# Regrouping the second phase of a fused macaron layer: query chunks with feed-forward blocks, output blocks alone

**Profiler page.** One profiled execution on the slowest core, in us unless ns is written; L12 is line 12 of the kernel. 1 busy time (PEld: TensorE's weight loads), 2 busy tenths in 40 slices (PEclk: granted clock), 3 DMA queues, 4 the chain that ended last, 5 costly groups with the idle time before them and its releaser, 6 DMA issues.

```text
span 1664.2 us, 25252 instructions; the slowest of 8 cores (1655.0 to 1664.2 us)
## 1 busy us (share of the span) xinstructions
PE 1508.5 (91%) x7936; PEld 718.8 (43%) x7936; DVE 1159.8 (70%) x1874; ACT 980.8 (59%) x1263; POOL 321.6 (19%) x544
## 2 busy tenths in 40 slices
PE   3948699999999999999998899998899999899986
PEld 1424354454455445444443344444444444444433
DVE  0146677777777777777446778778777877877776
ACT  0324455555565565555557777766777776677742
POOL 3023222222222222222000011111111111111110
PEclk9989899999999999999999999999999999999988
DMA  9845333333332333331273033322333332223212
GB/s 154 207 70 143 99 114 127 127 127 127 127 108 95 127 127 103 108 119 53 102 196 108 14 114 127 126 74 93 113 115 114 127 127 76 96 108 115 89 64 89
DMA packets 35490, 185.16 MB, mean 111 GB/s; under 512 B 3360, under 2 KB 3360, under 8 KB 27168
## 3 DMA queue, kind: packets, MB, share of 16 engines
q1 hardware_dynamic: 27744, 168.88, 28.9%
q0 software_dynamic: 7616, 14.68, 5.9%
HBM read 114.34 MB, written 83.89 MB: 119 GB/s over the span
## 4 chain that ended last, share of the span: by engine, by line
PE 65%; ACT 14%; issue 9%; DVE 7%; DMA 3%; DVEq 2%; POOL 1%; ACTq 0%; POOLq 0%; SPq 0%
PE pp L276 35%; PE pp L269 25%; PE psT L282 4%; ACT rr L509 4%; ACT er L501 3%; ACT rr L502 2%; DVE tr L678 2%; DMA W<-A 2%; ACT tr L538 2%; DVEq L567 1%; DVE tr L697 1%; ACT rr L515 1%; DVE vb L666 1%; ACT L538 1%; DMA xr<-x 1%
## 5 line engine op out<-in xcount | busy, mean ns | idle before, releaser
L276 PE MATMUL pp<-u2f,W 128*128 128x512 bf16 x3072 | 696.7, 381 | 12.1 <-DVE tr L678 8.2
L269 PE MATMUL pp<-Mb,uf 128*128 128x512 bf16 x2048 | 470.2, 384 | 47.5 <-ACT uf L441 42.0
L276 PEld LDWEIGHTS pp<-u2f,W 128*128 128x128 bf16 x3072 | 295.0, 98 | 341.6 <-issue 20.1
L269 PEld LDWEIGHTS pp<-Mb,uf 128*128 128x128 bf16 x2048 | 201.4, 99 | 295.6 <-issue 61.7
L449 ACT ACTIVATE tr<-tr 128x1024 f32<-128x1024 f32 x64 | 67.7, 1057 | 337.6 <-DVE tr L591 337.6
L269 PE MATMUL pp<-W,vb 128*128 128x512 bf16 x1024 | 246.1, 396 | 14.4 <-DVE tr L697 12.9
L201 POOL TENSOR_SCALAR rs<-mv 128x1 f32<-128x1 f32 x128 | 43.5, 340 | 799.6 <-DVE mv L568 799.6
L565 DVE BATCH_NORM_STATS2 bst<-xr 128x6 f32<-128x512 f32 x192 | 131.7, 686 | 57.1 <-DMA xr<-x 55.4
L269 PEld LDWEIGHTS pp<-W,vb 128*128 128x128 bf16 x1024 | 102.6, 102 | 146.3 <-issue 41.2
L282 PE MATMUL psT<-ibf,u 128*128 128x128 bf16 x1536 | 119.1, 222 | 44.9 <-DVE uf L673 44.9
L608 DVE SCALAR_TENSOR_TENSOR er<-er,rr 128x512 f32<-128x512 f32 x128 | 88.1, 689 | 80.7 <-ACT rr L474 80.5
(11 more groups left out here) (49 smaller groups left out, 1562.5 us busy)
## 6 DMA issues: line engine op xcount, KB each, us to landing
xr<-x SPq DMA_DIRECT2D x16, 2048.0 KB, 12.6
y1sp<-xr SPq DMA_DIRECT2D x16, 2048.0 KB, 6.4
xr<-y1sp SPq DMA_DIRECT2D x16, 2048.0 KB, 10.2
out<-xr SPq DMA_DIRECT2D x64, 512.0 KB, 2.6
u2sp<-u2f SPq DMA_DIRECT2D x16, 1024.0 KB, 5.7
u2f<-u2sp SPq DMA_DIRECT2D x16, 1024.0 KB, 12.2
W<-A POOLq DMA_DIRECT2D x16, 256.0 KB, 29.5
W<-Wt POOLq DMA_DIRECT2D x8, 256.0 KB, 17.7
```

What stands on the lines that cost most here:

```text
L269: ins = t.matmul(out=pair[:, 512 * h: 512 * h + 512], lhsT=lhs[:, lcols(c): lcols(c) + 128], rhs=rhs[:, D * c + 512 * h: D * c + 512 * h + ...
L276: ins = t.matmul(out=bank, lhsT=w[:, D * d + 128 * c: D * d + 128 * c + 128], rhs=fm[:, TILE * d: TILE * d + TILE], start=(d == 0), stop=( ...
```

**Timings so far.**

| | before |
|---|---|
| time, median of 3 runs (lowest to highest) | 1666.65 us (1666.26 to 1666.87) |
| span of the profiled execution, slowest core | 1664.2 us |
| spans of the 8 cores | 1655.0 to 1664.2 us |
| busy, share of the span: TensorE / VectorE / ScalarE / GpSimd | 91% / 70% / 59% / 19% |
| the same in 1050 to 1150 us (phase two): TensorE / VectorE / ScalarE, us of 100 | 91.97 / 78.58 / 72.15 |
| the same in 300 to 400 us (phase one) | 100.00 / 77.69 / 56.91 |
| sixteen matmuls, start to next start in a full row (1160.55 to 1164.01) | 3.46 us |
| eight transposes, start to next start (1160.11 to 1160.55) | 0.44 us |

**Computes.**

```python
def ffn(x):                                   # tanh(x @ W @ A1 @ A2 + bias)
    return jnp.tanh(x @ W @ A1 @ A2 + bias)
def attn(x):                                  # per sequence: sums over s
    Q, K, v = fmap(x @ Wq + bq), fmap(x @ Wk + bk), x @ Wv + bv
    KV, Ksum = jnp.sum(K * v, axis=1), jnp.sum(K, axis=1)
    V = Q * KV[:, None, :] * (1.0 / (Q * Ksum[:, None, :] + 1e-06))
    return gelu(V @ Wo + bo)
x = x + 0.5 * ffn(_layernorm(x))
x = x + attn(_layernorm(x))
x = x + 0.5 * ffn(_layernorm(x))
```

**Change tried.** Within round k, TensorE now runs the query chunks of tile k with the transposes and feed-forward blocks of tile k-1 between them, and then the four output blocks of tile k alone; after the last round the feed-forward blocks of the last tile follow by themselves. Query chunks use four banks instead of six. The feed-forward result goes to four new buffers `Tf`, which lie in the weight buffer `W2` (unused in phase two), and ScalarE takes its tanh after the query stage, beside gelu, so that one table serves both. VectorE's list is laid out to match; `between` places its side work in the query stage. GpSimd and the DMA queues keep their programs. The diff, cut to its core:

```diff
+    Tf = [W2.bitcast(F32)[:, D * i: D * i + D] for i in range(4)]
...
-    QBANK = [PP[0][:, 0:512], PP[0][:, 512:1024], PP[1][:, 0:512], PP[1][:, 512:1024],
-             PP[2][:, 0:512], PP[2][:, 512:1024], PP[0][:, 0:512], PP[0][:, 512:1024]]
-    OPAIR = [PP[1], PP[0], PP[2], PP[1]]
-    FPAIR = [PP[2], PP[1], PP[0], PP[2]]
+    QBANK = [PP[0][:, 0:512], PP[0][:, 512:1024], PP[1][:, 0:512], PP[1][:, 512:1024]]
+    OPAIR = [PP[1], PP[2], PP[0], PP[1]]
+    FPAIR = [PP[2], PP[2], PP[2], PP[0]]
...
         def q_chunk(k, c):
             if c == 0:
                 t.wait_ge(s_u2ld[k % 2], 16 * (k // 2 + 1))
-            q_bank_free(k, c)
-            chunk_matmul(QBANK[c], W3, c, U2F[k % 2]).then_inc(p_q, 1)
+            if c >= 4:
+                t.wait_ge(a_q, 8 * k + c - 3)
+            elif k >= 1:
+                t.wait_ge(v_bo, 4 * (k - 1) + (3 if c < 2 else 4))
+            elif c < 2:
+                t.wait_ge(v_b1, NB)
+            else:
+                t.wait_ge(a_kr, 8 * NT - 1)
+                t.wait_ge(v_kv, 8 * NT - 1)
+            chunk_matmul(QBANK[c % 4], W3, c, U2F[k % 2]).then_inc(p_q, 1)
...
         def o_block(k, q):
             if q == 0:
-                t.wait_ge(v_V, 8 * (k + 1))
                 if k == 0:
                     t.wait_ge(s_wo, 16)
-                if k + 1 < NT:
-                    t.wait_ge(a_q, 8 * (k + 1) + 4)
+                t.wait_ge(a_q, 8 * (k + 1))
+            elif q == 1:
+                if k == 0:
+                    t.wait_ge(a_kr, 8 * NT)
+                    t.wait_ge(v_kv, 8 * NT)
                 else:
-                    t.wait_ge(v_bo, 4 * k)
-            elif q == 1:
-                if k + 1 < NT:
-                    t.wait_ge(a_q, 8 * (k + 2))
-                else:
-                    t.wait_ge(v_bf, 4 * (k - 2) + 3)
-            elif k == 0:
-                if q == 2:
-                    t.wait_ge(a_q, 14)
-                else:
-                    t.wait_ge(v_bo, 1)
+                    t.wait_ge(v_bf, 4 * (k - 1) + 3)
+            elif q == 2:
+                if k >= 1:
+                    t.wait_ge(v_bf, 4 * k)
             else:
-                t.wait_ge(v_bf, 4 * (k - 1) + q - 1)
-            block_matmul(OPAIR[q], Vb[k % 2], lambda c: TILE * c + 128 * q, W1).then_inc(p_o, 1)
+                t.wait_ge(v_bo, 4 * k + 1)
+            for h in range(2):
+                for c in range(NCH):
+                    if q == 0 and h == 0:
+                        t.wait_ge(v_V, 8 * k + c + 1)
+                    ins = t.matmul(out=OPAIR[q][:, 512 * h: 512 * h + 512],
+                                   lhsT=Vb[k % 2][:, TILE * c + 128 * q: TILE * c + 128 * q + 128],
+                                   rhs=W1[:, D * c + 512 * h: D * c + 512 * h + 512],
+                                   start=(c == 0), stop=(c == NCH - 1))
+            ins.then_inc(p_o, 1)
 
         def ffn2(k, q):
             b = 4 * k + q
             if q == 0:
-                if k + 2 < NT:
-                    t.wait_ge(a_q, 8 * (k + 2) + 6)
-                else:
-                    t.wait_ge(v_bf, 4 * k)
+                t.wait_ge(v_bo, 4 * k + 2)
+            elif q < 3:
+                t.wait_ge(v_bf, b)
             elif k + 1 < NT:
-                t.wait_ge(v_bo, 4 * (k + 1) + q)
-            elif q == 1:
-                t.wait_ge(v_bo, NB)
-            elif q == 2:
-                t.wait_ge(v_bf, 4 * (k - 1) + 3)
+                t.wait_ge(a_q, 8 * (k + 1) + 6)
             else:
-                t.wait_ge(v_bf, 4 * k + 1)
+                t.wait_ge(v_bo, 4 * k + 3)
             t.wait_ge(v_t3, b + 1)
             block_matmul(FPAIR[q], UF[b % 4], lambda c: 128 * c, Mb).then_inc(p_f2, 1)
...
-        for c in range(NCH):
-            q_chunk(0, c)
-        for k in range(NT + 1):
+        for k in range(NT):
+            b = 4 * (k - 1)
+            q_chunk(k, 0)
+            if k >= 1:
+                u3_transpose(b)
+            q_chunk(k, 1)
+            if k >= 1:
+                ffn2(k - 1, 0)
+            q_chunk(k, 2)
+            if k >= 1:
+                u3_transpose(b + 1)
+            q_chunk(k, 3)
+            q_chunk(k, 4)
+            if k >= 1:
+                ffn2(k - 1, 1)
+            q_chunk(k, 5)
+            if k >= 1:
+                u3_transpose(b + 2)
+            q_chunk(k, 6)
+            if k >= 1:
+                u3_transpose(b + 3)
+            q_chunk(k, 7)
+            if k >= 1:
+                ffn2(k - 1, 2)
+                ffn2(k - 1, 3)
             for q in range(4):
-                if k + 1 < NT:
-                    q_chunk(k + 1, 2 * q)
-                    q_chunk(k + 1, 2 * q + 1)
-                if k >= 1:
-                    u3_transpose(4 * (k - 1) + q)
-            for q in range(4):
-                if k < NT:
-                    o_block(k, q)
-                if k >= 1:
-                    ffn2(k - 1, q)
+                o_block(k, q)
+        for q in range(4):
+            u3_transpose(NB - 4 + q)
+            if q >= 1:
+                ffn2(NT - 1, q - 1)
+        ffn2(NT - 1, 3)
...
-        def q_stage(k, late):
+        def gelu(k, q):
+            b = 4 * k + q
+            a.wait_ge(v_bo, b + 1)
+            a.activation(out=Tr[b % 4], in_=Tr[b % 4], func=AF.Gelu_apprx_tanh).then_inc(a_g, 1)
+
+        def tanh2(k, q):
+            b = 4 * k + q
+            a.wait_ge(v_bf, b + 1)
+            a.activation(out=Tf[q], in_=Tf[q], func=AF.Tanh).then_inc(a_th2, 1)
+
+        for k in range(NT):
             for c in range(NCH + 2):
                 if c < NCH:
                     q_out(k, c)
-                if c == 1 and late is not None:
-                    norm3(late)
                 if 1 <= c <= NCH:
                     den_ln(k, c - 1)
                 if c >= 2:
                     den_inv(k, c - 2)
-
-        def gelu(k, q):
-            b = 4 * k + q
-            a.wait_ge(v_bo, b + 1)
-            a.activation(out=Tr[2 * (b % 2)], in_=Tr[2 * (b % 2)], func=AF.Gelu_apprx_tanh).then_inc(a_g, 1)
-
-        def tanh2(k, q):
-            b = 4 * k + q
-            a.wait_ge(v_bf, b + 1)
-            a.activation(out=Tr[2 * (b % 2) + 1], in_=Tr[2 * (b % 2) + 1], func=AF.Tanh).then_inc(a_th2, 1)
-
-        q_stage(0, None)
-        for k in range(NT + 1):
-            if k + 1 < NT:
-                q_stage(k + 1, 4 * k - 1 if k >= 1 else None)
-            elif k >= 1:
-                norm3(4 * k - 1)
-            for q in range(4):
-                if k < NT:
-                    gelu(k, q)
-                    if q >= 1:
-                        norm3(4 * k + q - 1)
-                if k >= 1:
-                    tanh2(k - 1, q)
+                if k >= 1 and c in (0, 2, 4):
+                    norm3(4 * (k - 1) + 1 + c // 2)
+            if k >= 1:
+                tanh2(k - 1, 0)
+                tanh2(k - 1, 1)
+                tanh2(k - 1, 2)
+            gelu(k, 0)
+            if k >= 1:
+                tanh2(k - 1, 3)
+            gelu(k, 1)
+            norm3(4 * k)
+            gelu(k, 2)
+            gelu(k, 3)
+        for q in range(1, 4):
+            norm3(4 * (NT - 1) + q)
+        for q in range(4):
+            tanh2(NT - 1, q)
...
+            v.tensor_tensor(out=Tf[q], in0=FPAIR[q], in1=BF, op=ALU.add).then_inc(v_bf, 1)
...
-        def q_stage(k, t3):
+        def between(k, c):
+            b = 4 * (k - 1)
+            if c == 0:
+                stats3(b + 3)
+            elif c == 1:
+                if k >= 2:
+                    resid3(b - 1)
+            elif c == 2:
+                bias_f(k - 1, 0)
+            elif c == 3:
+                u3_out(b + 1)
+            elif c == 5:
+                bias_f(k - 1, 1)
+                u3_out(b + 2)
+            elif c == 6:
+                u3_out(b + 3)
+            elif c == 7:
+                bias_f(k - 1, 2)
+
+        for k in range(NT):
             for c in range(NCH + 2):
                 if c < NCH:
                     q_feature(k, c)
                 if c >= 2:
                     attend(k, c - 2)
-                if t3 is not None and c % 2 == 1 and c < NCH:
-                    u3_out(t3 + c // 2)
-
-        q_stage(0, None)
-        for k in range(NT + 1):
-            if k >= 2:
-                resid3(4 * (k - 2) + 3)
-            if k + 1 < NT:
-                q_stage(k + 1, 4 * (k - 1) if k >= 1 else None)
-            else:
-                for q in range(4):
-                    u3_out(4 * (k - 1) + q)
-            for q in range(4):
-                if k < NT:
-                    bias_o(k, q)
-                if k >= 1 and q >= 1:
-                    resid3(4 * (k - 1) + q - 1)
-                if k < NT:
-                    resid2(k, q)
                 if k >= 1:
-                    bias_f(k - 1, q)
-                if k < NT:
-                    stats3(4 * k + q)
+                    between(k, c)
+            if k >= 1:
+                bias_f(k - 1, 3)
```

(46 more changed lines are left out.)

**Effect.** The kernel now needs 1.8% more time.

| | before | after |
|---|---|---|
| time, median (same chip, taken in turns) | 1666.45 us | 1695.71 us |
| ratio to before, 95% interval | 1 | 1.0177 (1.016 to 1.0194) |
| span of the profiled execution, slowest core | 1664.2 us | 1692.8 us |
| mean granted TensorE clock, 8 cores | 0.970 to 0.975 | 0.953 to 0.961 |
| one ordinary tile of phase two | 48.39 us | 51.20 us |

The changed kernel is 29.3 us slower. One of its four runs fell in a slower state of the chip (1882.59 us); the ratio leaves that run out, and without it the median is 1694.59 us.

A forecast was written before the change was run, and what follows sets the result against it. TensorE's work plus its waits for VectorE set a 47.7 us tile; from 893, fifteen tiles reach 1608.5, and about 28 more gives 1637 in the profile. With 2.4 as a time and 13 for the clock: 1652 us, range 1634 to 1670.

The forecast's parts named there:

- Bounds and waits: Ordinary phase-two tile: about 43 us of TensorE matmuls and transposes, no arithmetic removed; the rest of 48.39 us is waiting.
- the old second group of waits: Two TensorE waits of about 1.1 us among output and feed-forward blocks; should vanish, since output blocks run alone.
- The new waits: Query stage: about 3.6 us ahead of the second feed-forward block for VectorE's copy, another 0.9 us at the third.
- The tile without the clock: Ordinary phase-two tile in the new order, with durations of before: about 47.7 us against 48.39 us.
- The clock: TensorE in most phase-two tiles: a longer stall lowers the clock, costing about 1 us a tile, 13 in all.
- The prediction's path to a slower time: Low clock in every tile plus one more 1 us wait on VectorE: about 1676 us; slower had chance 0.16.
- Where the loss lands: Slow TensorE blocks in phase two: their low-clock loss was added to the kernel's time, 13 us in all.
- The two ends of the phase: Tile 0's output blocks run from near 880 to near 893; the last feed-forward blocks take about 28 us, against 60.
- The sum: Whole kernel: 1637 us in the profile, 2.4 more as a time, 13 for the clock; predicted 1652 us.

**Why the prediction was wrong.**

The forecast was 1652 us, faster; the kernel took 1695.71 and is slower. Main cause: in every ordinary tile TensorE now waits 3.85 us for a copy by VectorE, its clock falls to the lower level in that wait, and the block behind it takes 6.22 us, not 3.46. That is 2.76 us in each of 15 tiles, 41 us. With only the wait filled by useless matmuls, and the same waits on VectorE left, the tile fell from 51.20 to 48.43 us and the kernel to 1651.3.

Point by point:

- *Bounds and waits.* That no arithmetic goes away and that TensorE has about 43 us of work in a tile was right. That the old second group of waits, among the output and feed-forward blocks, vanishes was right too. The new waits were placed rightly and nearly sized: 3.6 and 0.9 us were foretold ahead of the second and third feed-forward blocks, 3.85 and 1.03 were measured. The forecast gave the long wait to the copy alone; its first 0.95 us is for a bias that frees the block's bank.
- *The tile without the clock.* Foretold 47.7 us, measured 48.43 with the clock kept full: 0.7 short, 11 us over 15 tiles. The two gaps, counted from where the next matmul could have started, are 4.01 and 1.19 us (1269.97 - 1265.96 and 1283.46 - 1282.27), since a full row of matmuls ends some 0.16 us after its next start; 43.2 us of matmuls and transposes + 4.0 + 1.2 is the 48.4 measured. So the new order, by its waits alone, gives no gain over the 48.39 of before.
- *The clock.* This is the step that failed. The prediction said that the longer stall costs "about 1 us a tile, 13 in all". It measures 2.76 us in every tile, 41 in all. Two things were undersized. The chance: the old wait of 2.41 to 2.59 us was followed by a lowered clock in nine of 13 tiles, the new one of 3.85 us in all 15 (their slow blocks take 6.22 to 6.26 us). And the price: the old one left part of a block at the low clock (4.8 to 5.3 us long, where a full-speed one is 3.62), the new one nearly a whole block. The prediction's path to a slower time had the low clock in every tile, but at too low a price: it came to 1676 us.
- *Where the loss lands.* The forecast counted the low clock at full cost, and that was right for the new order; it isn't right for the old one. There a wait filled with useless matmuls raised the mean clock of 950 to 1550 us from 0.98 to 1.00, and the time stayed at 1663.45 against 1663.33 us. From the wait on, the chain that ended last runs through ScalarE and VectorE, and TensorE catches up in two later waits for VectorE before it is on the chain again. In the new order the next query chunk, and so everything behind it, waits for TensorE after the slow block. The one wait left behind it is 1.03 us with the slow block and with the filled wait alike, so nothing takes the loss up.
- *The two ends of the phase.* The output blocks of tile 0 started at 878.4 us (880 foretold, before 890.5) and ended at 894.5 (893); from the last tile's output blocks' end to the end it took 30 us (28). The kernel with the filled wait has the tile of before to 0.04 us and is 12.0 us faster than before (1651.3 against 1663.33), so the gain lies outside the ordinary tiles, at the ends. 12 gained and 41 lost make the 29 us measured.
- *The sum.* The time came out 43.7 us above the forecast: 28 from the clock (41 for 13), 11 from the waits, some 4 from the ends.

The wait itself came from the order of VectorE's list and from no engine's load. With the bias of the first feed-forward block and the second block's copy issued earlier, both ahead of the third query feature, the kernel took 1595.67 us, 0.9588 of the kernel before, with a tile of 44.72 us: 3.7 less than with the clock alone repaired. So the same regrouping is 4% faster than the kernel before once these two instructions no longer stand behind work that waits for ScalarE. What each of the two is worth alone was not tested.

**What to carry to other kernels.**

Price a wait on TensorE as its length plus the slow matmuls behind it, and ask whether a later wait takes that loss up: a block slowed by some 1.6 us cost nothing in the old order, and one slowed by 2.8 us cost all of it in the new. A few useless matmuls in a wait show in one run how much of a loss is the clock and how much the wait. When an in-order engine serves two chains, issue the short copy that TensorE waits for as soon as its input is there, ahead of work that waits for a third engine.

**What the runs showed of the hardware.**

TensorE's clock fell with the wait and not with the place in the tile. Behind 3.85 us (the changed kernel) it was low in all 15 tiles, behind 2.41 to 2.59 us (the kernel before) in nine of 13. With the wait filled in either kernel, or taken away by the earlier copy and bias, no wait over 1.33 us was left in the ordinary tiles, and the granted clock over 950 to 1550 us was 1.00 in all three. Length alone doesn't decide: behind a wait of 3.20 us near the end of the phase the clock read 1.00 in the changed kernel (1666.6 to 1671.0 us) and 0.56 in the one with the filled wait (1621.9 to 1628.5). Through most of the slow block, weight loads started 0.43 us apart, twice the 0.216 of a full-speed row (3.46 / 16), the lower of the two levels (1.2 against 2.4 GHz). The Trainium skill tells in "TensorE: Matmul & The Clock Gate", section "HAM oscillation — how this bites in real kernels", of a kernel that waits for data at each tile and begins each at half clock, so that the cost is paid per tile and not once; this trace agrees, with 0.54 granted over the same 7 us of 14 tiles in a row.
